# Shifted-sequence loads and stores in another layout, another order of SyncE's issues, and centre taps ahead of the evictions

**Trace summary.** One profiled execution on the slowest core, in us unless ns is written; L12 is line 12 of the kernel. 1 busy time (PEld: TensorE's weight loads), 2 busy tenths in 40 slices (PEclk: granted clock), 3 DMA queues, 4 the chain that ended last, 5 costly groups with the idle time before them and its releaser, 6 DMA issues.

```text
span 7556.8 us, 244251 instructions
## 1 busy us (share of the span) xinstructions
PE 5980.2 (79%) x89252; PEld 3275.1 (43%) x89252; DVE 5028.2 (67%) x8970; ACT 3591.4 (48%) x5626; POOL 2773.3 (37%) x3353
## 2 busy tenths in 40 slices
PE   7888888886668868886886886886888688799666
PEld 3333333333235535544553553554555355455322
DVE  3444444443559878886886986888789689666433
ACT  3444444442335545554554554554555455344355
POOL 0000000000126646654664664664566466355100
PEclk9999999998879989998998998998999899899888
DMA  6666666766645545554554554555555456455799
GB/s 228 262 260 264 264 262 262 264 261 215 170 119 152 149 126 142 149 153 116 149 154 113 150 152 109 158 154 129 141 149 155 114 150 155 138 175 172 285 426 415
DMA packets 818380, 1428.39 MB, mean 189 GB/s; under 512 B 87384, under 2 KB 517176, under 8 KB 759480
## 3 DMA queue, kind: packets, MB, share of 16 engines
q1 hardware_dynamic: 817976, 1423.42, 60.3%
HBM read 865.31 MB, written 557.85 MB: 188 GB/s over the span
## 4 chain that ended last, share of the span: by engine, by line
SPq 32%; PE 15%; issue 10%; DMA 9%; DVE 8%; ACT 1%; POOL 1%; DVEq 0%; POOLq 0%; ACTq 0%
SPq L527 13%; SPq L553 6%; DMA result<-arena 3%; SPq L514 2%; SPq L519 2%; DMA arena<-s_spill 2%; PE bank L1352 2%; DVE arena L1108 2%; SPq L516 2%; PE bank L1361 2%; DMA arena<-in_x 2%; DMA arena<-y_spill 1%; SPq L532 1%; SPq L533 1%; DVE arena L1025 1%
## 5 line engine op out<-in xcount | busy, mean ns | idle before, releaser
L1025 DVE SCALAR_TENSOR_TENSOR arena<-arena,dww 128x512 f32<-128x512 f32 x1792 | 1747.7, 1026 | 36.7 <-ACT arena L796 36.7
L1254 PE MATMUL bank<-arena 32*128 32x512 f16 x15360 | 967.5, 402 | 298.2 <-ACT arena L756 277.3
L969 DVE TENSOR_SCALAR arena<-bank 128x512 f32<-128x512 f32 x512 | 329.9, 686 | 1025.8 <-PE bank L1254 1025.8
L804 ACT ACTIVATE arena<-arena,dwb 128x512 f32<-128x512 f32 x256 | 184.8, 722 | 1357.4 <-DVE arena L1030 1357.4
L1254 PEld LDWEIGHTS bank<-arena 32*128 32x128 f16 x15360 | 395.5, 97 | 866.1 <-ACT arena L756 340.3
L696 POOL TENSOR_TENSOR arena<-arena 128x512 f32<-128x512 f32 x256 | 401.4, 1568 | 968.0 <-DVE arena L1120 968.0
L1352 PE MATMUL bank<-arena,wbc_h 128*64 128x512 f16 x3072 | 471.2, 450 | 313.7 <-DMA arena<-s_spill 275.2
L1108 DVE SCALAR_TENSOR_TENSOR arena<-arena,bank 128x64 f32<-128x64 f32 x2048 | 573.8, 280 | 151.9 <-PE bank L1401 86.8
L704 POOL TENSOR_TENSOR rs<-ssq,minus_half 128x8 f32<-128x8 f32 x256 | 496.2, 1938 | 438.8 <-DVE ssq L1134 438.8
L656 POOL MEMSET arena<- 128x780 f32 x2 | 1.5, 748 | 1777.0 <-SPq L508 1777.0
L756 ACT ACTIVATE arena<-bank 128x512 f32<-128x512 f32 x512 | 275.5, 589 | 546.6 <-PE bank L1254 546.6
(11 more groups left out here) (224 smaller groups left out, 12636.3 us busy)
## 6 DMA issues: line engine op xcount, KB each, us to landing
stack_spill<-arena SPq DMA_DIRECT2D x256, 1024.0 KB, 4.0
arena<-stack_spill SPq DMA_DIRECT2D x257, 512.0 KB
arena<-s_spill SPq DMA_DIRECT2D x1024, 128.0 KB
arena<-stack_spill SPq DMA_DIRECT2D x514, 192.0 KB
arena<-y_spill SPq DMA_DIRECT2D x72, 1024.0 KB, 9.7
arena<-center_spill SPq DMA_DIRECT2D x257, 256.0 KB
arena<-in_x SPq DMA_DIRECT2D x257, 256.0 KB
arena<-in_x_planes SPq DMA_DIRECT2D x128, 512.0 KB, 4.1
```

Of the source, the lines that this page charges most:

```text
L1025: dve.scalar_tensor_tensor(rows(acc_odd) if j == 7 else sum_j, block_source(u, j), dww[:, j:j + 1], sum_j, ALU.mult, ALU.add).then_inc(dw_ ...
L1254: ins = mm(bank[r][:], tw[g, j * TG:j * TG + 4 * MB], xx[g, bs, XB + COFF[j]:XB + COFF[j] + W], start=n == 0, stop=n == len(work) - 1)
```

**Starting point.**

| what | value |
|---|---|
| median of three runs | 7550.6 us |
| profiled execution, its own time | 7558.56 us |
| its span | 7556.8 us |
| busy over the span | PE 79%, DVE 67%, PE weight loads 43%, ACT 48%, POOL 37% |
| DMA | 1428.39 MB, mean 189 GB/s, 818380 packets |
| 1000 to 2000 us (phase A) | PE busy 790.34 us, DVE 419.06, ACT 386.39; clock 0.91; DMA share 0.69, 243 GB/s |
| 3200 to 5000 us (t and g together) | PE busy 1427.75 us, DVE 1471.55, ACT 940.12; clock 0.91; DMA share 0.53, 140 GB/s |
| SyncE's waits in 3200 to 5000 us | 71.7 us for x1 (DVE), 65.0 for s (ACT), 45.6 for TensorE, 5.1 for the lo half of s, 4.6 for a store |
| chain that ended last | SPq 32%, PE 15%, issue 10%, DMA 9%, DVE 8% of the span |

**Computes.**

```python
B, C, H, W = 8, 128, 128, 128                      # x: (8, 128, 128, 128) f32
# layer 0
s = nnstacking(x)                                   # 5 shifted copies, 5*C channels
y = conv(s, w1, dil 1) + conv(s, w2, dil 8) + conv(s, w3, dil 12)     # depthwise
x = conv(y, w4, 1x1) + x
# layer 1
o = silu(dwconv3x3(lin1(x)))
s = einsum('bcl,cd->bld', o, fc_in_w)               # DM = 32
y1 = mamba2(s, W_in[0], conv_w[0], ...)             # DI = DS = 64, 4 taps (DC), 1 head
y2 = flip(mamba2(flip(s), W_in[1], conv_w[1], ...))
o = batchnorm((y1 + y2) @ fc_out_w)
out = sigmoid(conv4(o)) * x + x

def mamba2(u, ...):
    zxbcdt = u @ W_in                               # z, x, B, C and dt
    xBC = silu(causal_dwconv1d(xBC, conv_w, conv_b))
    dt = softplus(dt + dt_bias); dA = exp(dt * -exp(A_log))
    h = dA * h + dt * x (outer) B;  y = h @ C       # scan over the sequence
    y = rmsnorm((y + D * x) * silu(z)) * norm_w
    return y @ W_out
```

**Modification.**

- `s` is spilled as (image, row, half, position) and no more as (half, image, row, position). A tile's store writes 48 rows (34 with content, 14 of zeros, from 14 more zero columns of the projection's weights) and both halves with one DMA: 2 DMAs for a tile instead of 4.
- The shifted load puts (row, tap) on the 128 partitions, no more (tap, row): partition 4*row + tap. It is still 4 DMAs of 128 KB for a tile. The weights are laid out to match on the host.
- SyncE's order in a step: the scan's shifted loads first, then the store of x1, the loads of the next t tile, the store of the scan's output, and then the store of `s`. Before: x1, the t loads, the shifted loads, `s`, the scan's output.
- In phase A, DVE does the three small instructions of the next channel's centre taps ahead of its first evictions.

```diff
 PAD = DC - 1
-NS = DM + 2
+ND = DM + 2
+NS = 48
...
         e_d = nc.dram_tensor("edge_spill", (C, P * B * NE), F32, kind="Internal").ap()
-        s_t = nc.dram_tensor("s_spill", (2, B, NS, LP), F16, kind="Internal").ap()
-
-        s_win = [bass.AP(s_t.tensor, h * B * NS * LP, [[NS * LP, B], [1, DC], [LP, DM], [1, LP - DC]]) for h in range(2)]
+        s_t = nc.dram_tensor("s_spill", (B, NS, 2, LP), F16, kind="Internal").ap()
+
+        s_win = bass.AP(s_t.tensor, 0, [[NS * 2 * LP, B], [2 * LP, DM], [1, DC], [LP, 2], [1, LP - DC]])
...
         fcT = sb("fcT", [DM, C])
-        inw = sb("inw", [P, 2, 257])
+        inw = sb("inw", [P, 2, 256])
+        dtw = sb("dtw", [DM, 2])
+        now = sb("now_w", [P, 2, DI])
         cw = sb("cw", [P, 2, 192])
...
-        zeros = sb("zeros", [NS, (LP - L) * B], F16)
+        zeros = sb("zeros", [NS, (LP - L) * B * 2], F16)
         mid_mask = sb("mid_mask", [P, NSTACK, MB])
...
             for dst, name in ((w4, "w4T"), (bs3, "bs3"), (mid_mask, "mid_mask"), (b4, "b4"), (lin1, "lin1_w"),
-                              (lin1b, "lin1_b"), (dww, "dw_w"), (dwb, "dw_b"), (inw, "inw"), (cw, "cw"), (cbB, "cbB"),
+                              (lin1b, "lin1_b"), (dww, "dw_w"), (dwb, "dw_b"), (inw, "inw"), (dtw, "dtw"), (now, "now_w"), (cw, "cw"), (cbB, "cbB"),
                               (cbC, "cbC"), (cbx, "cbx"), (dtb, "dtb"), (nega, "A_log"), (dskip, "dskip"),
...
                     for h in range(2):
-                        sp.dma_start(s_t[h, :, :, first:end].rearrange("b r l -> r b l"),
+                        sp.dma_start(s_t[:, :, h, first:end].rearrange("b r l -> r b l"),
                                      zeros[:, 0:(end - first) * B].rearrange("r (b l) -> r b l", b=B)).then_inc(padded, 16)
...
                     for h in range(2):
-                        sp.dma_start(s4[g.slot][d][:, h, :], s_win[h][g.b, :, :, bass.ds(first, T)]).then_inc(s4_loaded[g.slot], 16)
+                        sp.dma_start(s4[g.slot][d][:, h, :], s_win[g.b, :, :, h, bass.ds(first, T)]).then_inc(s4_loaded[g.slot], 16)
...
             def step(t, g):
+                if g and not (g.known and g.c > NT - 3):
+                    load_s4(g.back(-2))
                 u = t and t.on(1)
...
                     load_y(t.next(1))
-                if g and not (g.known and g.c > NT - 3):
-                    load_s4(g.back(-2))
+                if g and g.on(1):
+                    store_y(g.on(1))
                 u = t and t.on(4)
...
                     for k in range(2):
-                        for h in range(2):
-                            sp.dma_start(s_t[h, u.b, :, bass.ds(u.i * T + (PAD + k * T // 2), T // 2)], s_sb[u.slot][k * DS:k * DS + NS, h, :]).then_inc(s_stored[u.slot], 16)
+                        sp.dma_start(s_t[u.b, :, :, bass.ds(u.i * T + (PAD + k * T // 2), T // 2)], s_sb[u.slot][k * DS:k * DS + NS, :, :]).then_inc(s_stored[u.slot], 16)
                 if g and not t and not (g.known and g.c > NT - 3):
...
                     load_past(g.back(-2))
-                if g and g.on(1):
-                    store_y(g.on(1))
...
                 for k in range(2):
-                    sp.wait_ge(s_stored[k], b * (32 * NT) + (32 * NT + DCREDIT))
+                    sp.wait_ge(s_stored[k], b * (16 * NT) + (16 * NT + DCREDIT))
                     sp.sem_inc(passed, 1)
...
                 for h in range(2):
-                    sp.dma_start(dtc_h[:, h], s_t[h, b, DM:NS, PAD:PAD + L].rearrange("r (c t) -> c r t", t=P)).then_inc(dt_loaded, 16)
+                    sp.dma_start(dtc_h[:, h], s_t[b, DM:ND, h, PAD:PAD + L].rearrange("r (c t) -> c r t", t=P)).then_inc(dt_loaded, 16)
                 for c in range(2):
...
                     act.wait_ge(fc_done, u.count())
-                    act.wait_ge(s_stored[u.slot], u.back(2).dma(4))
+                    act.wait_ge(s_stored[u.slot], u.back(2).dma(2))
                     act.activation(s_sb[u.slot][:, 0, :], misc_bank[0:DS + NS, 0:T // 2], ACT.Copy).then_inc(s_done, 1)
...
             dve.tensor_tensor(wtok[:, :, 0:DI], inw[:, :, 64:128], cw[:, :, 0:64], ALU.mult).then_inc(vprep, 1)
-            dve.tensor_copy(wtok[P - DM:P, 0, DI:P], inw[P - DM:P, 0, 0:DI]).then_inc(vprep, 1)
-            dve.tensor_copy(wtok[0:DM, 1, DI:P], inw[0:DM, 1, 0:DI]).then_inc(vprep, 1)
+            dve.tensor_copy(wtok[:, :, DI:P], now[:]).then_inc(vprep, 1)
+            dve.memset(fcdt[:, ND:NS], 0.0).then_inc(vprep, 1)
             dve.tensor_tensor(wbc[:], inw[:, :, 128:256], cw[:, :, 64:192], ALU.mult).then_inc(vprep, 1)
...
-            def split(ch):
+            def centre_taps(ch):
...
+
+            def split(ch):
+
...
+                if after:
+                    centre_taps(after)
                 evict(ch, 0)
...
+            centre_taps(Chan(0, 0))
             split(Chan(0, 0))
...
     bands, mid_mask = toeplitz(c0["conv_w1"].reshape(5, C), c0["conv_w2"].reshape(5, C, 3, 3), c0["conv_w3"].reshape(5, C, 3, 3))
+    w_in = m["mam_in_w"].transpose(1, 0, 2)
+    now = np.zeros((DM, DC, 2, DI), np.float32)
+    now[:, DC - 1, 0], now[:, 0, 1] = w_in[:, 0, 0:DI], w_in[:, 1, 0:DI]
     arrays = {
...
         "fc_in": m["fc_in_w"], "fcT": m["fc_in_w"].T,
-        "inw": np.tile(m["mam_in_w"].transpose(1, 0, 2), (DC, 1, 1)),
-        "cw": np.repeat(taps, DM, axis=0),
+        "inw": np.repeat(w_in[:, :, 0:256], DC, axis=0), "dtw": w_in[:, :, 256], "now_w": now.reshape(P, 2, DI),
+        "cw": np.tile(taps, (DM, 1, 1)),
         "cbB": col(m["mam_conv_b"][:, DI:DI + DS].reshape(P)),
...
         "cbx": rows(m["mam_conv_b"][:, 0:DI]),
```

More of the change, by code:

```diff
@@ L731, in _ @@
         def _(act):
-            act.wait_ge(w_in, 16 * 25)
+            act.wait_ge(w_in, 16 * 27)
             act.activation(nega[:], nega[:], ACT.Exp).then_inc(aprep, 1)
@@ L736, in _ @@
             act.wait_ge(pprep, 3)
-            act.activation(fcdt[:, DM:NS], bank[1][:, 0:2], ACT.Copy).then_inc(aprep, 1)
+            act.activation(fcdt[:, DM:ND], bank[1][:, 0:2], ACT.Copy).then_inc(aprep, 1)
             act.wait_ge(aprep, 3)
@@ L895, in _ @@
         def _(dve):
-            dve.wait_ge(w_in, 16 * 25)
+            dve.wait_ge(w_in, 16 * 27)
             dve.wait_ge(prep, 17)
@@ L1217, in _ @@
             mm = pe.matmul
-            pe.wait_ge(w_in, 16 * 25)
+            pe.wait_ge(w_in, 16 * 27)
             pe.wait_ge(vprep, 2)
@@ L1222, in _ @@
             ins.then_inc(pprep, 1)
-            mm(bank[1][:, 0:2], fcT[:], inw[0:DM, :, 256], start=True, stop=True)
+            mm(bank[1][:, 0:2], fcT[:], dtw[:], start=True, stop=True)
             mm(bank[2][:, 0:C], outT[:], fco[:], start=True, stop=True).then_inc(pprep, 1)
```

**Estimate beforehand.** It took TensorE and its handoffs to bound phase A, and SyncE's nearly pauseless issuing to starve TensorE in the block stage, with DVE limiting the gain: 7550.6 - 250 - 165 = 7135.6, about 7135 us, range 6960 to 7330 us.

**After the run.** Change in run time: -8.7%.

The kernel with the change takes 6897.11 us (median of four runs, 6893.97 to 6898.21), against 7551.0 us for the kernel before on the same chip: a ratio of 0.9133, 95% interval 0.9117 to 0.9149. That is 654 us less, outside the range of the prediction on the fast side. The profiled execution's span is 6892.2 us, 664.6 us under that of before.

A forecast was written before the change was run, and what follows sets the result against it.

The forecast's parts named there:

- Phase A, the mechanism: Phase A: ACT's tap conversion waits 2.5 us for DVE's centre taps behind DVE's evictions, so TensorE stands 2.2 us per channel.
- the term of 250 us: Phase A: centre taps moved ahead take back 250 us of TensorE's 277.3 us of stops, since DMA share 0.69 must rise.
- Block stage, the mechanism: Block stage: SyncE issues nearly without pause, TensorE waits 275.2 us for shifted loads; fewer stores and loads first remove most waits.
- the new partition order as free: Block stage: the shifted loads' new partition order, like the 14 extra rows, was taken to cost nothing.
- 1.0 us a step: Block stage: two issues fewer for the store of s per step, about 2 x 0.48 = 1.0 us of SyncE's queue.
- the term of 165 us: Block stage: gain of 165 us, 60% of TensorE's 275.2 us of waits, bounded by DVE busy 1471.55 of 1800 us.
- The way to the other side: Block stage: (row, tap) loads at twice the issue cost, 4.4 us more per step, giving some 8310 us; chance of slower 0.07.

**Why the prediction was wrong.**

The main cause has two parts, each shown by a run. In phase A (372 of 654 us) TensorE stopped 2.2 us in each channel for ACT's evictions and so lost its full clock again and again; with the centre taps alone moved ahead, the kernel takes 7180 us and that phase's clock stays at 1.00. In the block stage (283 us) SyncE was the pacer: shifted loads that use 4 of the core's 16 DMA engines stood right behind the next tile's 1.5 MB of loads and held SyncE while it issued them (1115 ns for one at the median, 555 ns in the kernel after), and its step was longer than that of the engines (median 17.34 us, 16.31 after). With every other part of the change in place, these two things together cost 111 us (7008 us against 6897), where each of them alone cost 7 and 17 us. The kernel with the old stores as well took 7196 us, another 188 us; that kernel also lacks the new layout of `s` in HBM, and no run tells the two apart. Either the new order of issues or the new partition order of the loads is enough to bring the time back to 6914 or 6913 us with the stores still old.

- **Phase A, the mechanism: right.** The prediction said that ACT's conversion of the taps waits for DVE behind DVE's own evictions, and that moving the centre taps frees ACT. With the centre taps alone moved, phase A ended at 1405.3 us in place of 1777.0.
- **Phase A, the size: the term of 250 us was too small; it measured 372.** Two things went wrong. The prediction took 27 us off the 277.3 us of TensorE's waits for ACT, for a DMA share of 0.69 that would have to rise. It rose to 0.90, with 333 GB/s, and nothing waited for it: TensorE was 99% busy. And it left out the clock. The granted clock was 0.95 from 200 to 1700 us; the phase's 177.5 us at half clock, with TensorE busy in 175.6 of them, are about 88.7 us of lost work, which came back with the stops gone (matmuls of the same group: 402 ns to 375 ns on average). 277.3 + 88.7 = 366 us was there to be read in the trace of the kernel before.
- **Block stage, the mechanism: right as far as it went, and short of one way.** The prediction said that SyncE issues nearly without a pause, that TensorE waits for its shifted loads, and that fewer stores and a place ahead of the other loads relieve SyncE; it took the new partition order as free. The place is enough by itself: with the old partition order and the old stores of 34 rows both put back, so that of the three parts only the order of SyncE's issues was new, the kernel took 6914 us, on a chip where the kernel before takes 7654 us. What the prediction left out is that the partition order is enough by itself too: with the old order of issues and the old stores, it took 6913 us. (Both kernels have the new layout of `s` in HBM.) Either one brings the issue of a shifted load down to 0.6 to 0.7 us; the partition order alone also halves the transfer of a tile's loads, from 6.6 to 3.3 us. With the new place given, the partition order adds about 7 us, so to count it as nothing cost the sum little. The stores were credited with 1.0 us a step, which would be about 220 us; they matter only while SyncE is the pacer (188 us with both other parts old, the new layout of `s` included) and cost 1 us when put back alone.
- **Block stage, the size: the term of 165 us was too small; it measured 294 in the trace and 283 between kernels.** It was taken as 60% of TensorE's 275.2 us of waits for the shifted loads, because DVE was busy for 1471.55 of 1800 us. Both readings were too tight. The whole wait row would still have been less than the gain. The rest is not attributed row by row; the likely reading is that the lateness of a queue that paces a loop also shows as waits on engines that were themselves held up, and as half clock (after phase A, 1176.9 us at half clock fell to 852.3). And DVE's busy share of 0.82 left 18%; it went to 0.87, as in this window of the kernel after:

```profile
2560.00:4160.00 1600.00, 1312.41 (x17668) 806.11 (x17667) 1398.50 (x2394) 887.68 (x1444) 981.86 (x1147) 0.94 0.53 151
```

- **The way to the other side: did not happen.** It was that a shifted load with (row, tap) on the partitions would cost SyncE twice as much to issue. It cost half, 555 ns at the median, and 599 ns with the old order of issues put back.
- **Where the gain stops.** The step's median is 16.3 us in the kernel after and in the five variants with one of the three parts (partition order, order of issues, stores), or one of the two harmless pairs, undone. SyncE has 3.8 us of slack in it in the kernel after. What bounds it now is, by the chain that ended last, the exchange between DVE and TensorE, which lead that chain with 22% and 33% of the span. This is also the likely reason why the parts do not add up: a relief that takes SyncE's step below 16.3 us gives nearly all there is, and a second or third one almost nothing.
- **What stays open.** Why the issue lasts longer when the few-queue loads stand behind the others is argued and not shown: the likely reading is that the queues of those few DMA engines were still full and SyncE had to wait for room, but no view here shows a queue's depth. How the 188 us divide between the old stores and the old layout of `s` in HBM is open; the stores' issues, summed over a step, are 0.7 us longer with both old, and the shifted loads are the same. Nor is it known why the kernel with the old partition order and the old order of issues takes 68 us more on one chip than on another.

**What to carry to other kernels.**

Look at the leading dimension of each DMA: here a load with 4 in front used 4 DMA engines and took twice as long as one with 32, and a store of 34 rows used 2. Read SyncE's issue durations against their minimum: here a median at twice the minimum (1115 against 537 ns), in a queue that seldom waited, went with a SyncE that paced the loop, and the gain was the distance to the next engine's step rather than the wait row of the engine that was starved. When several reliefs of one queue go in together, undo them in pairs: each can be enough by itself, and then each looks worthless when it alone is undone. When a stop of TensorE recurs in each iteration and the trace shows half clock around it, add half of TensorE's busy time at half clock to the waits before sizing its removal.

**What the runs showed of the hardware that I had not expected.**

- Phase A then ran at 333 GB/s and a DMA share of 0.90 with TensorE 99% busy and a clock of 1.00.
- The kernel before took 7551 to 7568 us where most kernels were timed and 7654 us on one chip, while the one variant near 6900 us timed on that chip was within 17 us of the others. That kernels paced by SyncE are the ones that show the difference between chips is suggested by this and not shown.
